# Scan decays on ScalarE, a projection ahead of its norm, and attention's projection between the last batches

## The diff under test

Three parts. Decays of 13 of the 16 iterations are made by ScalarE, head by head (iterations 0, 1 and 8 stay on GpSimd). The Mamba output projection is applied to the gated values before the norm's factors are known: the forward half in the scan's last iterations and around the sums of squares, the backward half behind them; VectorE applies the forward factors and ScalarE the backward ones as the tiles leave PSUM. The squares of the backward direction are summed by TensorE over three blocks, without VectorE, and the turned tiles use two sets of banks. Attention's output projection is placed between the last three rounds for seven of the nine tiles, with the residual's additions and the statistics of the next norm tile by tile. Some loads and waits move along.

```diff
+        BY_POOL = (0, 1, 8)
+        OP_BANK = (3, 3, 0, 0, 1, 1, 2, 2, 4)
+        TURN_BANK = ((3, 0, 1), (2, 4, 7), (3, 0, 1))
...
             for n in range(2, len(ITS) + 2):
+                if n in BY_POOL:
+                    decays(n)
                 if n < len(ITS):
-                    decays(n)
                     sums(n)
...
+                if n == 12:
+                    pool.wait_ge(S["ld_inw"], 16 * 9)
+                    for k in range(2 * KD):
+                        pool.tensor_scalar(outw[:, k, :], outw[:, k, :], normw[:, k:k + 1], 1.0, ALU.mult, ALU.mult).then_inc(S["outw_scaled"], 1)
...
-            def squares(d):
-                act.wait_ge(S["yz_ready"], 8 * (d + 1))
+            def squares(d, cols):
+                act.wait_ge(S["yz_ready"], 8 * d + cols.stop // L)
...
+            def decays(n):
+                d, b = ITS[n]
+                at = RD + DTC(d, b, 0)
+                for h in range(NH):
+                    c = at + h * NB
+                    ins = nc.scalar.activation(W[:, n % 2, h, :], step_t, ACT.Copy, scale=dts[:, c:c + 1])
+                ins.then_inc(S["w_act"], 1)
...
+                if n + 2 < len(ITS) and n + 2 not in BY_POOL:
+                    decays(n + 2)
...
-                    squares(0)
-            squares(1)
+                    squares(0, slice(0, T))
+            squares(1, slice(0, 6 * L))
+            squares(1, slice(6 * L, T))
...
+                if n >= 14:
+                    out_project0(n - 14)
                 back(n)
...
+            for t in (2, 3):
+                out_project0(t)
+            pe.wait_ge(S["gm_ready"], len(ITS))
+            pe.wait_ge(S["sq_added"], 1)
+            for t in range(TT):
+                mm(bank[7][0:rows(t), 2 * t:2 * t + 1], SQ[:, 0, t * P:t * P + rows(t)], ones[:, 0:1], start=True, stop=True)
+            pe.wait_ge(S["sq_ready"], 3 * KD)
+            for t in range(TT):
+                for k in range(KD):
+                    last = mm(bank[7][0:rows(t), 2 * t + 1:2 * t + 2], SQ[:, KD + k, t * P:t * P + rows(t)], ones[:, 0:1],
+                              start=k == 0, stop=k == KD - 1)
             last.then_inc(S["ss_ready"], 1)
+            for t in range(4, TT):
+                out_project0(t)
+            pe.wait_ge(S["yz_ready"], len(ITS))
+            for t in range(6):
+                out_project1(t)
+            turn_normed(0)
+            for t in range(6, TT):
+                out_project1(t)
+            turn_normed(1)
+            turn_normed(2)
...
                 skip(n)
-                if n == 12:
-                    add_squares(0)
-            add_squares(1)
+            add_squares(0)
...
+                v.tensor_scalar(BT[0:rows(t), t, 0:D], bank[OP_BANK[t]][0:rows(t), (t % 2) * D:(t % 2 + 1) * D],
+                                rs[0:rows(t), 2 * t:2 * t + 1], None, ALU.mult).then_inc(S["bt_dve"], 1)
...
+                if i >= 6:
+                    out_project(2 * (i - 6))
                 if i:
                     turn_probs(i - 1, 0)
                     turn_probs(i - 1, 1)
...
+                if i >= 6:
+                    out_project(2 * (i - 6) + 1)
...
+                if i == NB:
+                    out_project(6)
                 if i:
                     apply(i - 1)
...
+            out_project(7)
+            out_project(8)
```

More of the change, by code:

```diff
@@ L374, in build @@
         names = """ld_embed ld_tok ld_inw ld_mamba ld_ffw
-            const_ready iota_ready v_step img_ready img_out score_ready scoreT ids_ready gathered txt_ready
+            const_ready iota_ready v_step img_ready img_out scoreT gathered txt_ready
             h_loaded in_lead in_rest x_kept inproj z_evac x_evac dt_in dt_ready dt_act dt_arg
             convolved xc_ready xc_turned g_ready s_ready dtx_ready e_ready m_ready y_ready masks
-            w_made x_side gm_ready yd_ready yz_ready padded sq_ready sq_added ss_ready ss_std ss_inv op_ready bt_ready bt_turned bi_act bi_dve
+            w_made w_act w_sums bt_dve x_side gm_ready yd_ready yz_ready padded sq_ready sq_added ss_ready ss_std ss_inv op_ready bt_ready bt_turned bi_act bi_dve
             h1_ready h1_out f2_ready f2_out ln2_var ln2_std
             ld_q1t ld_q1 ld_q2 ld_small outw_scaled
-            q_gmax q_sqrt q_diag q_csb q_range q_range_all q_fac q_u q_ui q1_ready q1_turned q1_out q2_ready q2_turned q2_out
-            hq_mm hg_ready ham_ready ham_all hs_ready hr_ready hi_ready ot_mm ot_ready or_ready or_all
+            q_gmax q_sqrt q_diag q_csb q_range ranges_all q_fac q_u q_ui q1_ready q1_turned q1_out q2_ready q2_turned q2_out
+            hq_mm hg_ready ham_ready hs_ready hr_ready hi_ready ot_mm ot_ready or_ready
             of_ready om_ready oq_ready oq_turned h_ffn
@@ L435, in build @@
         TAIL = slice(L - 32, L)
+        BY_POOL = (0, 1, 8)
+        made_by = lambda n: (S["w_made"], 2 + BY_POOL.index(n)) if n in BY_POOL else (S["w_act"], 1 + sum(k not in BY_POOL for k in range(n)))
+        OP_BANK = (3, 3, 0, 0, 1, 1, 2, 2, 4)
+        TURN_BANK = ((3, 0, 1), (2, 4, 7), (3, 0, 1))
         HEADS = lambda d, u: slice(d * NH * 2 + u, d * NH * 2 + u + NH * 2 - 1, 2)
@@ L478, in v_uses @@
             return [at, at + 1]
+        FIRST_OUT = v_uses(6)[0]
+        OUT_BANK = (0, 1, 0, 1, 0, 1, 0, 2, 3)
         @block.sync
@@ L524, in _ @@
                 sp.dma_start(h0[b, 0:NI, :], img[(b % 2) * NI:(b % 2 + 1) * NI, b // 2, :]).then_inc(S["h_loaded"], 16)
-            sp.wait_ge(S["txt_ready"], 1)
+            sp.wait_ge(S["txt_ready"], 3)
             sp.dma_start(h0[:, NI:L, :].rearrange("b n d -> n b d"), txt).then_inc(S["h_loaded"], 16)
@@ L541, in _ @@
             sp.wait_ge(S["inproj"], 56)
-            load(outw, i["out_w"].rearrange("d (k p) n -> p (d k) n", p=P), "ld_ffw")
+            load(outw, i["out_w"].rearrange("d (k p) n -> p (d k) n", p=P), "ld_inw")
             load(ffw1, i["ffn_w1"].rearrange("(k p) n -> p k n", p=P), "ld_ffw")
@@ L629, in _ @@
             pool.memset(qs[:, :], 0.0).then_inc(S["const_ready"], 1)
-            pool.wait_ge(S["ids_ready"], 1)
+            pool.wait_ge(S["txt_ready"], 2)
             for b in range(NB):
@@ L672, in sums @@
                 d, b = ITS[n]
-                pool.wait_ge(S["w_made"], 2 * n + 2)
-                pool.tensor_copy(W[0:1, n % 2, :, P:L], vrow[d][:, b:b + NH * NB - NB + 1:NB, :]).then_inc(S["w_made"], 1)
+                pool.wait_ge(*made_by(n))
+                pool.tensor_copy(W[0:1, n % 2, :, P:L], vrow[d][:, b:b + NH * NB - NB + 1:NB, :]).then_inc(S["w_sums"], 1)
             def gate(n):
@@ L713, in _ @@
                     gate(n - 3)
+                if n == 12:
+                    pool.wait_ge(S["ld_inw"], 16 * 9)
+                    for k in range(2 * KD):
+                        pool.tensor_scalar(outw[:, k, :], outw[:, k, :], normw[:, k:k + 1], 1.0, ALU.mult, ALU.mult).then_inc(S["outw_scaled"], 1)
             gate(len(ITS) - 1)
-            pool.wait_ge(S["ld_ffw"], 80)
-            for k in range(2 * KD):
-                pool.tensor_scalar(outw[:, k, :], outw[:, k, :], normw[:, k:k + 1], 1.0, ALU.mult, ALU.mult).then_inc(S["outw_scaled"], 1)
             pool.wait_ge(S["y_ready"], 16)
             pool.dma_start(FWH[:, :].rearrange("p (k n) -> p k n", n=HID), i["ffn_w1"].rearrange("(k p) n -> p k n", p=P)).then_inc(S["in_lead"], 16)
-            pool.wait_ge(S["ld_ffw"], 80)
+            pool.wait_ge(S["ld_ffw"], 64)
             pool.wait_ge(S["in_lead"], 16 * 7)
@@ L729, in _ @@
             pool.wait_ge(S["q_range"], 2)
-            pool.partition_all_reduce(qs[:, 16:18], qs[:, 14:16], P, RMAX).then_inc(S["q_range_all"], 1)
+            pool.partition_all_reduce(qs[:, 16:18], qs[:, 14:16], P, RMAX).then_inc(S["ranges_all"], 1)
             pool.wait_ge(S["ham_ready"], 1)
-            pool.partition_all_reduce(qs[:, 31:32], qs[:, 30:31], P, RMAX).then_inc(S["ham_all"], 1)
+            pool.partition_all_reduce(qs[:, 31:32], qs[:, 30:31], P, RMAX).then_inc(S["ranges_all"], 1)
             pool.wait_ge(S["or_ready"], 1)
-            pool.partition_all_reduce(qs[:, 42:44], qs[:, 40:42], P, RMAX).then_inc(S["or_all"], 1)
+            pool.partition_all_reduce(qs[:, 42:44], qs[:, 40:42], P, RMAX).then_inc(S["ranges_all"], 1)
             pool.wait_ge(S["y_ready"], 16)
@@ L778, in _ @@
                     pool.tensor_tensor(o, o, arc[0:r, 18 * (b % 2) + 3 * g:18 * (b % 2) + 3 * g + q].unsqueeze(2).to_broadcast([r, q, L]), ALU.mult).then_inc(S["p_norm"], 1)
-            pool.wait_ge(S["av_mm"], 2 * NB)
+            pool.wait_ge(S["proj_mm"], v_uses(NB - 1)[1] + 1)
             pool.dma_start(WSH[:, :], i["e_gate_up"][NE * P:(NE + 1) * P, :]).then_inc(S["ws_lead"], 16)
@@ L952, in _ @@
             nc.scalar.activation(ET.rearrange("p a b -> p (a b)"), bank[5][:, 0:RD // 4 * R], ACT.Exp, scale=-1.0).then_inc(S["e_ready"], 1)
-            def squares(d):
-                act.wait_ge(S["yz_ready"], 8 * (d + 1))
```

(132 more changed lines are left out.)

## The program it belongs to

```python
def _mamba2(u, ...):                      # for each direction; the backward one on the flipped sequence
    ...
    dA = exp(dt * A)                      # decays, per token and head (6 heads, state 16)
    h = h * dA_t + (dt_t * x_t) * B_t     # scan over 141 tokens
    y = einsum("bhpn,bn->bhp", h, C_t) + D * xh
    yz = y * silu(z)
    yz = yz * rsqrt(mean(yz * yz, -1) + 1e-5) * norm_w
    return yz @ out_w                     # 384 -> 192
bi = concatenate([forward, flipped backward], -1)
h = gelu(gelu(bi @ ffn_w1 + ffn_b1) @ ffn_w2 + ffn_b2)
# attention
attn = softmax(q @ k.T / 8)
out = (attn @ v) @ w_o + b_o              # 768 -> 192, added to the residual stream
```

## Where the time went without the edit

| | |
|---|---|
| median of three runs | 843.54 us |
| the profiled execution | 839.36 us, span 837.1 us |
| PE, DVE, ACT, POOL busy | 651.5, 512.0, 345.8, 288.0 us |
| mean granted TensorE clock | 0.869 |
| scan's main part | about 100 to 181 us of the span |
| from there to the feed-forward matmuls | 181 to 222 us |
| attention's rounds | 411 to 530 us |
| attention's output projection | 530 to 548 us |

### Its profile

How to read it: one execution, slowest core, us unless ns; L and a number is a source line. 1 busy time by engine, 2 the same in 40 slices (tenths; PEclk the granted TensorE clock), 3 DMA queues, 4 the chain that set the end, 5 groups by cost and what they waited for, 6 DMA issues and landing times.

```text
span 837.1 us, 13176 instructions
## 1 busy us (share of the span) xinstructions
PE 651.5 (78%) x4834; PEld 570.9 (68%) x4834; DVE 512.0 (61%) x1288; ACT 345.8 (41%) x757; POOL 288.0 (34%) x287
## 2 busy tenths in 40 slices
PE   3249898969699228541999988879579999999994
PEld 3249665659698122121878877869579999999994
DVE  2278797975202796663286877149237777778761
ACT  0039544333331124521456564124115665556641
POOL 3631776844000000025233333300740254444533
PEclk9769997978799755565899999979979999999998
DMA  7700001041000500039000000200451677777743
GB/s 221 191 6 4 2 1 56 31 114 57 0 1 1 146 0 1 0 85 283 5 2 6 3 5 3 76 1 1 166 215 61 181 222 240 225 232 210 210 111 63
DMA packets 37062, 71.98 MB, mean 86 GB/s; under 512 B 6937, under 2 KB 27636, under 8 KB 34662
## 3 DMA queue, kind: packets, MB, share of 16 engines
q0 software_dynamic: 12528, 46.81, 19.0%
q1 hardware_dynamic: 24470, 24.33, 10.5%
HBM read 60.94 MB, written 10.67 MB: 86 GB/s over the span
## 4 chain that ended last, share of the span: by engine, by line
PE 60%; DVE 17%; issue 8%; ACT 5%; DMA 4%; POOL 3%; SPq 1%; POOLq 0%; DVEq 0%; ACTq 0%
PE bank L1700 9%; PE bank L1667 3%; PE bank L1670 3%; PE bank L1668 3%; PE bank L1671 3%; PE bank L1669 3%; PE bank L1426 2%; PE bank L1388 2%; PE bank L1628 2%; PE bank L1538 1%; PE bank L1222 1%; PE bank L1279 1%; DMA v_both_lead<-in_w_v 1%; PE bank L1581 1%; DVE big L1846 1%
## 5 line engine op out<-in xcount | busy, mean ns | idle before, releaser
L2233 DVE TENSOR_SCALAR big<-bank 128x256 f32<-128x256 f32 (+1 forms) x126 | 52.2, 414 | 67.2 <-PE bank L1671 48.5
L1175 ACT ACTIVATE big<-bank 128x256 f32<-128x256 f32 (+1 forms) x126 | 47.6, 379 | 62.6 <-PE bank L1671 54.1
L778 POOL TENSOR_TENSOR big<-big,arc 128x423 f32<-128x423 f32 (+1 forms) x48 | 37.8, 814 | 81.9 <-DVE arc L2196 81.9
L811 POOL DMA_INDIRECT total<-big,goal x32 | 54.2, 1695 | 23.3 <-ACT big L1165 14.4
L1667 PE MATMUL bank<-x_lead,w_lead 128*128 128x256 f32 x192 | 56.3, 293 | 0.0
L1670 PE MATMUL bank<-x_both,w_lead 128*128 128x256 f32 x192 | 54.5, 284 | 0.0
L1671 PE MATMUL bank<-x_both,w_rest 128*128 128x256 f32 x192 | 54.2, 282 | 0.0
L1669 PE MATMUL bank<-x_lead,w_rest 128*128 128x256 f32 x192 | 54.0, 281 | 0.0
L1668 PE MATMUL bank<-x_rest,w_lead 128*128 128x256 f32 x192 | 53.9, 280 | 0.0
L2176 DVE TENSOR_REDUCE amx<-bank 128x3 f32<-128x423 f32 (+1 forms) x48 | 25.9, 539 | 41.4 <-PE bank L1538 33.6
L2244 DVE SCALAR_TENSOR_TENSOR big<-big 128x256 f32<-128x256 f32 (+1 forms) x126 | 50.1, 410 | 0.0
(11 more groups left out here) (504 smaller groups left out, 2020.5 us busy)
## 6 DMA issues: line engine op xcount, KB each, us to landing
x_slots<-creg SPq DMA_DIRECT2D x2, 1552.0 KB, 17.2
big<-x_slots SPq DMA_DIRECT2D x16, 194.0 KB
big<-in_patches SPq DMA_DIRECT2D x1, 1536.0 KB, 7.7
areg<-in_e_gate_up SPq DMA_DIRECT2D x1, 1536.0 KB, 23.5
shared_lead<-in_e_gate_up POOLq DMA_DIRECT2D x1, 1536.0 KB, 6.8
wreg<-in_ffn_w SPq DMA_DIRECT2D x1, 1152.0 KB
ffw_lead<-in_ffn_w POOLq DMA_DIRECT2D x1, 1152.0 KB, 5.8
out<-total SPq DMA_DIRECT2D x2, 423.0 KB
```

The lines of the kernel that those rows point to most:

```text
L811: pool.indirect_dma_start(out=total, in_=YS[:, j % 2, q * D:(q + 1) * D], in_offset=None, out_offset=bass.IndirectOffsetOnAxis(ap=goal[:, ...
L1175: nc.scalar.activation(GS[:, n % 3, 0:w], bank[2 * (n % 2)][:, 0:w], ACT.Silu).then_inc(S["g_silu"], 1)
L2233: v.tensor_scalar(UM[:, n % 3, 0:w], bank[2 * (n % 2) + 1][:, 0:w], 10.0, -10.0, ALU.min, ALU.max).then_inc(S["u_clip"], 1)
```

## Measured

New time over old: 0.9772, so faster.

The changed kernel takes 824.39 us (median of ten runs, 822.99 to 828.73), the kernel before 844.69 us beside it. The ratio is 0.9772, 95% interval 0.9747 to 0.9796: faster by 2.3%, or 20 us.

A forecast was written before the change was run, and what follows sets the result against it. It saw the scan bound by VectorE, late iterations by TensorE, and output projections standing behind the scan and attention's last batch. Gains of 5 + 10 + 10 = 25 us gave 818 us, range 808 to 832.

The forecast's parts named there:

- the second term: Behind the scan: early forward projection, fewer VectorE adds and overlapped turns were to give 10 us.
- the first one: In the scan: VectorE's relief and the sum of squares moved out of the loop give 3 to 8 us, say 5.
- The reading that VectorE's mask product is slowed by GpSimd: In the scan: mask products average 1.76 us and range widely, read as slowed by GpSimd's accesses beside them.
- the estimated 1.7: In the scan: ScalarE's six 141-wide decay copies take below 3.1 us, nearer 1.7 us by estimate.
- The rival: In the scan: copies delay exponentials by 3.1 us in thirteen iterations, 40 us, about 863 us; chance of slower 0.03.
- about 4 us more: Behind the scan: the sums of squares grow from 18 to 36 matmuls, costing about 4 us more.
- A second step: Behind the scan: the two VectorE adds before the sums, 2.7 us, go.
- Attention, 10 us forecast: Attention's end: seven of nine projection tiles move into the last three rounds, 10 us gained, statistics included.
- 4 were forecast: In attention's last three rounds: 4 us come back as longer rounds, against perhaps 14 us leaving the end.

## Looking back

### Why the total was right and one of its three terms wrong

The forecast was 818 us in a range of 808 to 832, summed from 5 us in the scan, 10 us behind it and 10 us in attention; measured were 824.4 us, 20 us less than before. That the total lies in the range is in part luck: in the traces the second term came out 8.7 us smaller than forecast, and the first one 3.3 us larger.

**Main cause.** Two moves carry the result. Attention's output projection now runs for seven of nine tiles inside the last three rounds: with it alone put back behind the last round, the kernel took 832.3 us, 7.9 us more (6.5 us in the traces). And the scan is 8.3 us shorter in the traces. Of this, 5.8 us are the decays of the first twelve iterations leaving GpSimd (nine of them; the others stayed there): with only these put back the kernel took 831.4 us and the scan up to the twelfth iteration 60.4 us instead of 54.6.

**The scan, 5 us forecast, 8.3 us seen.** The reading that VectorE's mask product is slowed by GpSimd held: 1.04 us alone, 2.12 us beside a GpSimd product, and with GpSimd products that nobody reads added to the changed kernel it took 828.4 us, and the mean rose from 1145 to 1595 ns. These lighter products brought back 2.7 us of the 5.8 up to the twelfth iteration; that the rest is contention too was not shown. The remaining 2.5 us come in the last four iterations, where the changed kernel fits 2.3 us of projection as well. Some 1.0 us of them is TensorE's clock: the last iteration's `back` took 2.43 us before, with the granted clock at 0.50 from 178.1 us on, and 1.39 us at 1.00 after. Two adds of VectorE for the forward direction's squares (1.86 us in the chain for one, 2.25 us for the other) also left that stretch, but what they are worth there was read from the traces and not isolated. ScalarE's six copies took 1.9 us in a row, near the estimated 1.7. The rival, that they delay the exponentials everywhere, was not seen: the traced chain begins at 133.5 us, and from there on copies stand in it once, with 1.81 us at 140.7 us.

**Behind the scan, 10 us forecast, 1.3 us seen: this step failed.** The forecast took the sums of squares to grow from 18 to 36 matmuls and added "about 4 us more" for it. That term was mis-sized: the 3.92 us in the chain were one direction only, nine matmuls in 18 passes; the other direction's nine had run while TensorE waited for VectorE. After the change the chain holds 9 and 27 matmuls, 72 passes, 14.42 us: 10.5 us more, not 4. All but the first few of them ran at granted clock 0.50 (1.2 GHz); the 54 of the backward direction took 0.209 us each. With the backward squares added on VectorE and the 54 passes cut to 18, the sums fell by 7.5 us in the trace and the kernel took 813.1 us. A second step was wrong as well: two VectorE adds ahead of the sums were to go. The backward direction's went, but the forward direction's moved there from the scan, and 3.3 us of adds (1.25 + 2.06) stand in the chain again. So the way from the last `back` to the sums got shorter by 2.6 us only. These 2.6 us, the 3.7 us that left the projection and 5.4 us from overlapped turns make 11.7 us, and the sums took 10.5 of them back. Ordering matters too: with five projection tiles ahead of the sums the kernel took 817.7 us.

**Attention, 10 us forecast, 9.6 us seen**, in the parts forecast: 13.7 us leave the end, some 6 us (4 were forecast) come back as longer rounds, and 2.1 us of statistics are hidden.

**What wasn't forecast.** The moves lean on one another. With all decays on GpSimd but the rest of the change kept, the kernel took 839.2 us, 15 us more than the change. In its trace the weights' scaling, moved into the scan, stands ahead of GpSimd's late decays (4.02 us); TensorE waits some 4 us, and behind that some 6 us more are lost at granted clock 0.50. With the last four iterations' decays on ScalarE these 10 us were gone. The scaling alone was put back in no run. The gap between the 14.8 us of the two traces and the 20 us of the medians stays open: only one execution of before was traced, a quick one. The longer executions of before tend to have a lower mean granted clock (0.872 in one of 840.4 us, 0.858 in one of 848.1 us), but in which stretch is not known.

### What to carry to other kernels

When work is swapped from one engine to another (adds on VectorE for more matmuls on TensorE), price it on the new engine by passes in the trace, at the clock granted there, and check whether the old copy of that work ran inside a wait: then it cost nothing before. Look at VectorE's spread of durations for one shape; two levels, a GpSimd instruction apart (1.04 and 2.12 us here), suggest that moving GpSimd's work to ScalarE can pay where VectorE sets the pace. Moving work into a gap can pay where the trace shows the gap on the same engine; check what else stands in that engine's queue.

### What the runs showed of the hardware

A one-column matmul against a 128x128 float32 stationary costs two passes, 0.103 us each at granted clock 1.00 (18 in 1.86 us) and 0.209 us at 0.50 (54 in 11.28 us). The Trainium skill, page "TensorE: Matmul & The Clock Gate", section "LDWEIGHTS (loading the stationary operand)", gives columns divided by 1.2 in ns, by an estimate 107 ns for 128 columns; the pass at full clock agrees, the one at half clock takes twice that. With five projection tiles put ahead of the sums of squares, TensorE was busy without a break, and its clock fell from 2.4 to 1.2 GHz at 183.5 us, during such matmuls, which had begun at 178.8 us. It was back at 2.4 GHz at 194 us, behind 192-column matmuls that began at 189.3 us. In the changed kernel itself, where TensorE had stood for 2.3 us before these matmuls, the low clock lasted from 180 to 197 us; which of the two brought it down there is not shown.
